# Vision-transformer block with a soft mixture of experts: one logits product moved ahead of an accumulation, and the comparison of token maxima moved from VectorE to GpSimd

### What is the reference?

```python
logits = (einsum('tzd,ed->tze', x, phi_w) + phi_b).reshape(t, z, 64, 32)   # experts, slots
D = softmax(logits, axis=3)                # over the 32 slots of an expert
C = softmax(logits, axis=2)                # over the 64 experts of a slot
X = clip(einsum('tznp,tzd->npd', D, x), -33000, 65000)
X = tanh((X - mean(X)) * rsqrt(var(X) + 1e-5))
Y = einsum('npd,ndH->npH', X, expert_w) + expert_b
y = einsum('tznp,npH->tzH', C, Y)
h = layernorm(h + y)
```

### Which lines change?

One product, `logits(20, 1)`, is issued by TensorE ahead of `accumulate(18)`, the last of the first pass, instead of behind it. The two VectorE instructions that compare the token maxima of both passes are gone from each of the 19 steps of the second pass. In their place GpSimd does three instructions behind its normalisation: a difference, the minimum of the difference and zero, and the minimum of the negated difference and zero. ScalarE's wait for `f_cs` is as it was.

```diff
+            def token_maxima(t):
+
+                pool.wait_ge(l_sub, TT + t + 1)
+                g_.tensor_tensor(cmx[:, t], mxn[:, 0, t], mxn[:, 1, t], ALU.subtract).then_inc(f_cw, 1)
+                pool.wait_ge(f_cw, t + 1)
+                g_.tensor_scalar(mxn[:, 0, t], cmx[:, t], 0.0, None, ALU.min)
+                g_.tensor_scalar(mxn[:, 1, t], cmx[:, t], -1.0, 0.0, ALU.mult, ALU.min).then_inc(f_cs, 1)
...
             for n in range(HALF_TILES):
                 normalise(n)
+                if n >= TT:
+                    token_maxima(n - TT)
...
             def dispatch(n):
-                half, t = n // TT, n % TT
...
                 token_subtract(n)
-                if half:
-                    dve.wait_ge(l_sub, n + 1)
-                    link(dve, v.tensor_tensor(cmx[:, t], mxn[:, 0, t], mxn[:, 1, t], ALU.max), f_cw, t + 1)
-                    v.tensor_tensor(mxn[:, :, t], mxn[:, :, t], cmx[:, t].unsqueeze(1).to_broadcast([NP, 2, SL]), ALU.subtract
-                                    ).then_inc(f_cs, 1)
                 if not last:
                     token_sums(n)
...
                 elif n + 2 > TT:
                     logits(TT + 1, 0)
+                    logits(TT + 1, 1)
                 accumulate(n)
             for n in range(TT, HALF_TILES):
-                if n + 1 < HALF_TILES:
+                if TT < n < HALF_TILES - 1:
                     logits(n + 1, 1)
```

### Where does the old version spend its time?

How to read it: one execution, slowest core, us unless ns; L and a number is a source line. 1 busy time by engine, 2 the same in 40 slices (tenths; PEclk the granted TensorE clock), 3 DMA queues, 4 the chain that set the end, 5 groups by cost and what they waited for, 6 DMA issues and landing times. The chain is left out here.

```text
span 854.8 us, 11293 instructions
## 1 busy us (share of the span) xinstructions
PE 816.5 (96%) x4170; PEld 576.6 (67%) x4170; DVE 698.6 (82%) x1160; ACT 347.0 (41%) x530; POOL 225.9 (26%) x181
## 2 busy tenths in 40 slices
PE   6999989999999999989999998999989899999997
PEld 5887666566566667846666664655656488888886
DVE  1438989989999995478999978999998699989982
ACT  2468786845852322362222233333232422222221
POOL 4320000011002111122222222322315356556562
PEclk9999999999999999999999999999999999999999
DMA  6610020000000120325354621352526633433400
GB/s 195 173 57 1 1 99 1 1 12 6 3 12 12 35 91 17 102 70 188 132 173 132 151 85 50 114 181 99 173 102 218 229 124 120 158 111 119 158 13 23
DMA packets 46205, 79.93 MB, mean 94 GB/s; under 512 B 6329, under 2 KB 34503, under 8 KB 46151
## 3 DMA queue, kind: packets, MB, share of 16 engines
q1 hardware_dynamic: 46151, 79.21, 27.9%
HBM read 54.43 MB, written 24.77 MB: 93 GB/s over the span
## 5 line engine op out<-in xcount | busy, mean ns | idle before, releaser
L1446 PE MATMUL PS<-arena 128*128 128x512 f32 x304 | 142.2, 602 | 7.5 <-DVE arena L991 6.8
L1458 PE MATMUL PS<-arena 128*128 128x256 f32 x608 | 141.2, 382 | 0.0
L1499 PE MATMUL PS<-arena 128*128 128x256 f32 x608 | 137.7, 379 | 0.0
L1458 PEld LDWEIGHTS PS<-arena 128*128 128x128 f32 x608 | 114.1, 190 | 34.2 <-issue 20.4
L503 POOL TENSOR_TENSOR arena<-arena 128x1024 f32<-128x1024 f32 x38 | 72.4, 1906 | 206.9 <-DVE arena L998 206.9
L1499 PEld LDWEIGHTS PS<-arena 128*128 128x128 f32 x608 | 112.4, 190 | 14.7
L680 ACT ACTIVATE arena<-arena 128x1024 f32<-128x1024 f32 x38 | 40.2, 1057 | 168.3 <-DVE arena L984 168.3
L1446 PEld LDWEIGHTS PS<-arena 128*128 128x128 f32 x304 | 56.1, 190 | 61.1 <-issue 48.3
L714 ACT ACTIVATE arena<-PS 128x512 f32<-128x512 f32 x76 | 41.3, 595 | 131.0 <-PE PS L1490 131.0
L517 POOL TENSOR_TENSOR arena<-arena 128x1024 f32<-128x1024 f32 x38 | 90.4, 2401 | 11.1 <-DVE arena L1084 11.1
L477 POOL TENSOR_TENSOR arena<-arena 111x1 f32<-111x1 f32 (+1 forms) x22 | 15.7, 715 | 286.2 <-DVE arena L952 286.2
(11 more groups left out here) (138 smaller groups left out, 1238.9 us busy)
## 6 DMA issues: line engine op xcount, KB each, us to landing
lg_scratch<-arena SPq DMA_DIRECT2D x38, 512.0 KB, 3.0
arena<-lg_scratch SPq DMA_DIRECT2D x19, 1024.0 KB, 5.2
arena<-in_L_ffn_expert_w_dram SPq DMA_DIRECT2D x32, 512.0 KB, 5.3
arena<-in_x_dram SPq DMA_DIRECT2D x9, 648.0 KB
h_scratch<-arena SPq DMA_DIRECT2D x21, 111.0 KB
out_dram<-arena SPq DMA_DIRECT2D x18, 128.0 KB, 1.8
arena<-in_L_ffn_phi_w_dram SPq DMA_DIRECT2D x1, 2048.0 KB, 9.7
arena<-in_L_ffn_expert_b_dram SPq DMA_DIRECT2D x4, 512.0 KB, 6.6
```

The source lines that it names most:

```text
L1446: ins = t_.matmul(bank, h1T[:, t, k], phiT[:, k, cols], start=k == 0, stop=k == KD - 1)
L1458: ins = t_.matmul(PS[:, 4 + b, (j % 2) * D:(j % 2 + 1) * D], dn[n % 2][:, j * NP:(j + 1) * NP], h1[:, t, :], start=False, stop=False, skip ...
L1499: ins = t_.matmul(PS[:, 6 + t % 2, 0:D], ct[t % 2][:, s], yt[:, s], start=s == 0, stop=s == SC - 1)
```

### How fast was the old version?

| | |
|---|---|
| median of 3 runs | 855.84 us (855.74 to 856.72) |
| profiled execution, its own time | 856.47 us |
| profiled execution, span | 854.8 us |
| TensorE busy in the span | 816.5 us (96%) |
| VectorE busy | 698.6 us (82%) |
| ScalarE busy | 347.0 us (41%) |
| GpSimd busy | 225.9 us (26%) |
| DMA of HBM, mean | 93 GB/s |
| first pass, steady state | about 6.9 us a step |
| second pass, 506.7 to 655.7 us | 18 steps |

### What happened to the run time?

Faster: a run takes 0.81% less time than it did.

The changed kernel took 851.35 us (median of 7, 848.88 to 853.25), the kernel before 857.49 us (median of 7, 855.74 to 859.97). The medians stand 6.1 us apart. The ratio on record, which is not the quotient of the medians, is 0.9919, with a 95% interval of 0.9899 to 0.9939: 0.0081 of 857.49 us is 6.9 us less, between 5.2 and 8.7. The profiled execution has a span of 848.4 us beside the 854.8 us of before.

A forecast was written before the change was run, and what follows sets the result against it. TensorE was taken to bound the second pass except for three waits; 2.58 + 0.98 + 0.49 = 4.05 us, with a quarter of the clock's loss 4.4 us, gave 851.4 us, 8 times in 10 between 849.6 and 854.0.

The forecast's parts named there:

- The moved product: Ahead of the first pass's last accumulation it finds its bank free, and the first wait, 2.58 us, goes whole.
- VectorE without the comparisons: In the second pass, 0.98 of the second wait's 1.42 us go, and 0.49 of the third's 2.82 us.
- GpSimd and ScalarE: Each second-pass step, three GpSimd instructions cost perhaps 0.9 us in idle time; ScalarE's exponential comes later, nearly a tie.
- The way to the other side: In the second pass, ScalarE queues behind GpSimd, VectorE's sums slip about 1 us a step; about 861 us; slower 0.06.
- the clock's term: Behind the third wait, a shorter wait may spare up to 1.6 us of clock loss; a quarter was taken.
- The tail: Behind the second pass, it starts from TensorE's last expert products and should move with it one to one.

### Why was the prediction right on the waits and took too little for the clock?

**What made the kernel faster.** TensorE bounded the second pass except in three waits for VectorE's subtraction of the token maxima, 2.58, 1.42 and 2.82 us. In the changed kernel they are 0, 0.42 and 2.34 us, which is 4.06 us less; the prediction had 4.05. Measured were 6.1 us by the medians and 6.9 by the ratio (5.2 to 8.7). Of the rest the profiles name one part: a stretch at half the TensorE clock behind the third wait, which costs 1.7 us and was in the profiled execution of the kernel before and not in that of the changed one. How often it is in the executions that were not profiled, and so how much of the difference in time it makes, is not shown.

**The moved product** was said to find its bank free ahead of the last accumulation of the first pass and to remove the first wait whole. That is what happened: with this move alone the waits were 0, 1.41 and 2.81 us, and the kernel took 3.8 us less than before by the ratio (2.3 to 5.1). VectorE works on step 20 while TensorE accumulates, so that the bank of the product after it is free when TensorE comes.

**VectorE without the comparisons** was said to bring 0.49 us for each step over which VectorE is the limit just before a wait, two steps before the second wait and one before the third, and nothing elsewhere. With the comparisons on GpSimd alone the waits were 2.59, 0.41 and 2.34 us, and the kernel took 2.5 us less (1.1 to 3.9). With only the comparisons of steps 28, 29 and 32 on GpSimd, beside the moved product, the waits were those of the whole change and the kernel took 6.3 us less than before (4.8 to 7.8). With that of step 32 put back on VectorE as well, the third wait went from about 2.34 to 2.81 us. Three comparisons of nineteen carry all that the move does for TensorE's waits. They are those that lie between VectorE's last wait for TensorE and TensorE's wait for VectorE: in the kernel before, VectorE waits at 575.72 us and TensorE at 597.70, with two comparisons between, and VectorE at 607.82 and TensorE at 623.90, with one. The words of the prediction that VectorE waits for TensorE almost everywhere are too strong, as it does so in six places of the pass from 530 us on; but behind the other comparisons such a wait comes before TensorE's next, and a shorter VectorE only makes it longer.

**GpSimd and ScalarE** were said to bear the new work, at about 0.9 us a step, with ScalarE nearly in a tie. The three instructions took 0.88 us. In the closest steps, 0.2 us lay between the end of ScalarE's exponential of the differences and the end of the subtraction that its next exponential needs (537.96 and 538.20 us, 646.20 and 646.38), in the others 0.3 to 5.4 us. The way to the other side, ScalarE standing behind GpSimd and VectorE behind ScalarE a microsecond in each step, showed in one step of the pass alone, 22, where VectorE waited 1.21 us: there the table load and the first tanh stand behind the exponential of the differences in ScalarE's queue. At step 20 VectorE waited 2.68 us, which I had not foreseen; with the product moved and all comparisons left on VectorE a wait of 2.19 us stands in the same place, so it comes with the moved product. VectorE now has step 20 ready before ScalarE has copied the four sums of the first pass out of PSUM, and those copies are ahead in ScalarE's queue. Neither wait reached TensorE, as VectorE came back in time for the next bank. The page "Perfetto Trace Analysis" in the Trainium skill, section "Optimizing Scalar/DVE Operations", warns that work moved between GpSimd and VectorE might not help, as they share a port of SBUF. Here VectorE's token subtraction took 1.22 us and GpSimd's large multiplication 1.91 us before and after, and no cost of sharing is to be seen.

**The step that was mis-sized is, as far as is known, the clock's term.** The prediction took a quarter of the 1.6 us that it saw behind the third wait, 0.4 us, and so came to 4.4 us in all, where 6.1 were measured by the medians and 6.9 by the ratio. The granted clock of 0.96 that it read there is a mean over 620 to 660 us; from 624 to 628 it is 0.57. In the profiles the stretch at half clock costs 1.61 to 1.74 us whole; in all but the lowest of these it runs on into the accumulation. With a third wait of 2.8 us it was there in three profiles of three; with one of 2.3 us in two of five. One of these two was of the kernel with the comparisons alone on GpSimd, the other of the whole change, with a span of 850.5 us; the two profiles of the whole change without it have 848.4 and 848.6 us. Both with the stretch, the kernel before (854.8 us) and the changed one (850.5 us) differ by 4.3 us, which is the sum of the waits and little else. Whether the shorter wait makes the stretch rarer, or eight profiles only look so by chance, stays open: with the third wait put back to 2.8 us (the comparison of step 32 on VectorE again) the kernel took 0.5 us more in the medians than the whole change in the same series, which is what the wait costs by itself, where 2.2 us were expected if the clock always came with it.

The clock differs between executions of one kernel by more than this stretch makes, which lowers its mean over the whole span by about 0.002 (0.998 in a profile that has the stretch and next to nothing else, 1.000 in one without it). Of 18 executions of the kernel before, six had a mean granted clock of 0.992 or less and took 857.3 to 860.7 us, and the other twelve, at 0.993 or more, took 855.5 to 856.9. The changed kernel has executions at 0.988 to 0.992 as well. None with so low a mean was profiled, so where they lose the clock is not known. Over three series of the same two kernels the medians stood 6.1, 6.6 and 4.9 us apart.

**The tail** was to move one to one with TensorE's last expert products, and did within a microsecond: from the first transpose behind the pass to the end it is 191.5 us before and 190.6 after. Most of that difference is the load of the stored exponentials that VectorE waits for, 10.90 us before and 10.19 after. It was 8.4 to 10.7 us in the profiles of the experiments, without a pattern by kernel.

That the time forecast, 851.4 us, meets the measured 851.35 us so closely is luck: the gain was 1.7 us larger than forecast, and the kernel before took 857.49 us in the longer series and not the 855.84 us that I started from, 1.65 us more.

### What carries over to other kernels?

Where one engine is busy almost throughout, list its waits and cost the change against each of them: shorter work on another engine pays only in the steps between that engine's last wait for the busy one and the busy one's wait for it, here three of nineteen. A product whose buffer is already free belongs ahead of a long piece of work that does not need it, so that the engine that reads it works under that piece. A wait may also cost what the clock loses behind it, and where that comes and goes between executions of one kernel, as here, compare profiles that both have it or both lack it.

### What did the runs show of the hardware?

- The granted clock of TensorE fell to its lower level (1.2 GHz) behind waits of 2.3 to 2.8 us that followed sixteen small expert products of 32 weight columns each, in five of eight profiles; the matmuls behind took 1.61 to 1.74 us more. It did not fall behind the wait of 2.58 us at step 20, which followed eight logits matmuls of 128 weight columns, nor in the kernel with the comparisons alone on GpSimd behind its 2.59 us at the same place. The two places differ in what TensorE did before the wait; no run isolated that.
- The same comes and goes in a part that no edit touched. In the attention block, behind a wait of 1.74 us that follows sixteen small matmuls (weights of 37 x 64 and 37 columns each), sixteen matmuls took 6.26 to 6.38 us in six of eight profiles and 4.70 and 4.71 us in the other two. In the kernel before the granted clock was 0.80 there, from 184 to 192 us.
- Three small GpSimd instructions on 128 x 32 float32 took 252, 296 and 329 ns, against 252 ns for one of the same shape on VectorE. In GpSimd's idle time they cost TensorE no wait here, but what ScalarE does with the result waits for GpSimd's large instruction ahead of them, 1.91 us, and for the three themselves, 0.88 us: 3.2 us a step.
